# Query and key parts in DRAM scratch: three stored tiles each instead of five and three, and runs of 8 KB in the loads

## The diff under test

The scratch tensors are laid out as (part, feature, head, token), so that one partition of a load reads its eight heads as one run of 8 KB. Both q and k are stored as three tiles, 12 stores of 128 KB for each attention in place of 16. The eight products are ordered so that products 0 to 2 use q part 0, products 3 to 5 q part 1, and products 6 and 7 q part 2, each with k parts 0, 1, 2. A load of q reads one part with a broadcast over two or three products; a load of k reads two or three parts that lie side by side. A stack is still six loads and 2 MB, but the first, which takes 256 of the 512 columns, loads q product by product (eleven loads). The counts of the semaphores follow.

```diff
@@ -43,12 +43,18 @@
 ROW_RING = 32
 BIAS_RING = 6
 NEG = -1e30
-PARTS_Q = 5
-PARTS_K = 3
-
-STACK = [(0, 2, 0, 0), (2, 3, 1, 0), (5, 3, 2, 0)]
-PAIRS = [((q0 + j) % 3, (k0 + j) % 3) for _, n, q0, k0 in STACK for j in range(n)]
+PARTS = 3
+
+STACK = [(0, 3, 0), (3, 3, 1), (6, 2, 2)]
+PAIRS = [(q, j) for _, n, q in STACK for j in range(n)]
 EARLY = 2 * P
+
+
+def stack_count(c, attentions):
+
+    first = len(PAIRS) - len(STACK) if c == 0 and attentions else 0
+    return 16 * (2 * len(STACK) * attentions + first)
+
 
 ALU = mybir.AluOpType
 ACT = mybir.ActivationFunctionType
@@ -559,8 +565,8 @@
         freq = scratch[:, 5, 104:105]
 
 
-        q_dram = nc.dram_tensor("q_parts", (H, PARTS_Q, DH, S), BF16).ap()
-        k_dram = nc.dram_tensor("k_parts", (H, PARTS_K, DH, S), BF16).ap()
+        q_dram = nc.dram_tensor("q_parts", (PARTS, DH, H, S), BF16).ap()
+        k_dram = nc.dram_tensor("k_parts", (PARTS, DH, H, S), BF16).ap()
         spare = bias[:, 3, :, :].rearrange("p h k -> p (h k)")
         select = spare[:, 0:6 * P].bitcast(BF16).rearrange("p (e x m) -> p e x m", e=2, x=6)
         ident32 = spare[:, 6 * P:6 * P + 32]
@@ -700,17 +706,21 @@
         def stack(eng, s, l, c):
 
             a, hs = ATT[s, l], slice(c * HH, (c + 1) * HH)
-            eng.wait_ge(parts_out[2 * c], 16 * PARTS_Q * (a + 1))
-            eng.wait_ge(parts_out[2 * c + 1], 16 * PARTS_K * (a + 1))
+            eng.wait_ge(parts_out[2 * c], 16 * PARTS * (a + 1))
+            eng.wait_ge(parts_out[2 * c + 1], 16 * PARTS * (a + 1))
             if a:
                 eng.wait_ge(s_psum, groups_before(UNITS * (a - 1) + UNITS // 2 * (c + 1)))
             cols = slice(EARLY if a + c == 0 else 0, S)
-            for r, k, q0, k0 in STACK:
-                rows = slice(r * DH, (r + k) * DH)
-                eng.dma_start(qs[rows, hs, cols],
-                              q_dram[hs, q0:q0 + k, :, cols].rearrange("h p d t -> (p d) h t")).then_inc(stack_in[c], 16)
+            for r, n, q in STACK:
+                rows = slice(r * DH, (r + n) * DH)
+                if a + c == 0:
+                    for b in range(r, r + n):
+                        eng.dma_start(qs[b * DH:(b + 1) * DH, hs, cols], q_dram[q, :, hs, cols]).then_inc(stack_in[c], 16)
+                else:
+                    q_part = q_dram[q, :, hs, :].rearrange("d h t -> d (h t)")
+                    eng.dma_start(qs[rows, hs, :], q_part.unsqueeze(0).broadcast_to([n, *q_part.shape])).then_inc(stack_in[c], 16)
                 eng.dma_start(ks[rows, hs, cols],
-                              k_dram[hs, k0:k0 + k, :, cols].rearrange("h p d t -> (p d) h t")).then_inc(stack_in[c], 16)
+                              k_dram[0:n, :, hs, cols].rearrange("p d h t -> (p d) h t")).then_inc(stack_in[c], 16)
 
 
         @block.sync
@@ -754,12 +764,12 @@
                 a, c, is_k = ATT[s, l], i // 2, i % 2
                 hs = slice(c * HH, (c + 1) * HH)
                 if a:
-                    sp.wait_ge(stack_in[c], 96 * a)
+                    sp.wait_ge(stack_in[c], stack_count(c, a))
                 sp.wait_ge(lo_done, 4 * a + i + 1)
-                dram, n = (k_dram, PARTS_K) if is_k else (q_dram, PARTS_Q)
-                for j in range(n):
-                    sp.dma_start(dram[hs, j].rearrange("h d t -> h (d t)"),
-                                 parts[i][:, j % 3, :]).then_inc(parts_out[i], 16)
+                dram = k_dram if is_k else q_dram
+                for j in range(PARTS):
+                    sp.dma_start(dram[j, :, hs, :].rearrange("d h t -> h d t"),
+                                 parts[i][:, j, :]).then_inc(parts_out[i], 16)
 
             def store_part(s, i):
                 sp.wait_ge(ff_done, 2 * FFN[s, 2] + i + 1)
@@ -1102,7 +1112,7 @@
                 act.wait_ge(qk_psum, 4 * a + i + 1)
 
                 if a:
-                    act.wait_ge(parts_out[i], 16 * (PARTS_K if i % 2 else PARTS_Q) * a)
+                    act.wait_ge(parts_out[i], 16 * PARTS * a)
                 act.activation(parts[i][:, 0, :], dense_bank[QK_BANK[i]][:], ACT.Identity,
                                bias=bqk[l][:, i:i + 1]).then_inc(hi_done, 1)
 
@@ -1723,7 +1733,7 @@
                     pe.wait_ge(early_q_done, 4)
                     pe.wait_ge(early_k_done, 4)
                 if first == 2 * HH or first % UNITS in ((0, BATCH) if a == LAST_ATT else (0, UNITS // 2)) and first:
-                    pe.wait_ge(stack_in[hd // HH], 96 * (a + 1))
+                    pe.wait_ge(stack_in[hd // HH], stack_count(hd // HH, a + 1))
                 if g >= 2:
                     before, n_before = GROUPS[g - 2]
                     if unit(before)[1] == 0:
```

## The program it belongs to

```python
# block 0, and block 3 with attention_bias (4, 16, 512, 512) and src_mask
Q = (h @ Wq + bq).reshape(B, T, 16, 16).transpose(0, 2, 1, 3)
K = (h @ Wk + bk).reshape(B, T, 16, 16).transpose(0, 2, 1, 3)
scores = jnp.einsum('bhqd,bhkd->bhqk', Q, K) / np.sqrt(16)   # block 0: causal where
scores = jnp.einsum('bhqd,bhkd->bhqk', q / math.sqrt(16), k) + attention_bias
scores = jnp.where(src_mask, -jnp.inf, scores)
attn = softmax(scores); ctx = attn @ V; x + ctx @ Wo + bo; then the feed-forward
```

## The kernel as it stood

| what | value |
|---|---|
| median of 3 runs | 1067.31 us (1066.6 to 1068.29) |
| the profiled execution | 1064.49 us, span 1062.7 us |
| busy | PE 965.9 us (91%), DVE 660.3 (62%), ACT 674.6 (63%), POOL 397.7 (37%) |
| granted TensorE clock, mean | 0.989 |
| DMA | 154.78 MB, mean 146 GB/s, 118415 packets, 80988 of them under 2 KB |
| chain that ended last | PE 64%, DVE 14%, issue 7%, ACT 5%, POOL 4%, DMA 3%, SPq 2% (all of it L761) |
| DMA issues | bias x128, 512 KB, 4.6 us to landing; qs x30, 384 KB, 8.6 us; ks x30, 384 KB, 10.5 us; q_parts x80 and k_parts x48, 128 KB each |

### Profiler output for the unedited kernel

How to read it: one execution, slowest core, us unless ns; L and a number is a source line. 1 busy time by engine, 2 the same in 40 slices (tenths; PEclk the granted TensorE clock), 3 DMA queues, 4 the chain that set the end, 5 groups by cost and what they waited for, 6 DMA issues and landing times.

```text
span 1062.7 us, 21887 instructions
## 1 busy us (share of the span) xinstructions
PE 965.9 (91%) x7753; PEld 670.5 (63%) x7840; DVE 660.3 (62%) x1594; ACT 674.6 (63%) x1554; POOL 397.7 (37%) x651
## 2 busy tenths in 40 slices
PE   8687999898998999989999999998998969999888
PEld 6444657566666576566657576575676645757667
DVE  6687662837837748656863767748548755564651
ACT  4475575774776756757674756758847757475661
POOL 7501040202502951763120341725652057383601
PEclk9899999999999999999999999999999989999999
DMA  6888525134261654945726148685665686734510
GB/s 180 196 223 171 122 81 119 42 76 84 65 160 41 142 181 139 220 164 179 137 70 159 43 130 217 204 188 197 140 239 180 164 251 139 242 124 159 199 42 21
DMA packets 118415, 154.78 MB, mean 146 GB/s; under 512 B 13020, under 2 KB 80988, under 8 KB 118308
## 3 DMA queue, kind: packets, MB, share of 16 engines
q1 hardware_dynamic: 114196, 147.57, 51.6%
q0 software_dynamic: 1968, 3.97, 1.7%
q10 hardware_dynamic: 2144, 1.84, 0.5%
HBM read 134.47 MB, written 18.88 MB: 144 GB/s over the span
## 4 chain that ended last, share of the span: by engine, by line
PE 64%; DVE 14%; issue 7%; ACT 5%; POOL 4%; DMA 3%; SPq 2%; another core or an unknown queue 1%; ACTq 0%; DVEq 0%; POOLq 0%
PE bank L1631 13%; PE bank L1646 13%; PE bank L1760 11%; PE bank L1775 6%; PE bank L1587 4%; PE bank L1736 4%; DVE bias L1435 3%; DVE mrow L1425 3%; PE bank L1617 2%; SPq L761 2%; PE bank L1601 2%; DVE pT L1444 2%; PE bank L1740 2%; PE bank L1551 2%
## 5 line engine op out<-in xcount | busy, mean ns | idle before, releaser
L1066 ACT ACTIVATE bias<-bias,mrow 128x512 f32<-128x512 f32 x256 | 184.1, 719 | 181.5 <-DVE mrow L1435 180.0
L1435 DVE CUSTOM_DVE_ANT_0 bias<-bank,bias 128x512 f32<-128x512 f32 x256 | 175.0, 687 | 196.5 <-PE bank L1736 76.1
L1063 ACT ACTIVATE prob<-bank,mrow 128x128 f32<-128x128 f32 (+3 forms) x256 | 133.4, 526 | 146.4 <-DVE mrow L1425 145.1
L1026 POOL TENSOR_TENSOR bias<-bias,negmask 128x256 f32<-128x256 f32 x280 | 183.2, 685 | 95.3 <-DMA bias<-in_fside_Bx16xSxS 92.1
L1760 PE MATMUL bank<-ident,bias 128*128 128x128 f32 x1024 | 156.5, 276 | 29.3 <-ACT pT L1075 21.6
L1760 PEld LDWEIGHTS bank<-ident,bias 128*128 128x128 f32 x1024 | 124.2, 142 | 89.7 <-ACT bias L1066 35.5
L1425 DVE TENSOR_REDUCE mrow<-bank 128x1 f32<-128x512 f32 (+3 forms) x176 | 111.3, 636 | 96.5 <-PE bank L1743 95.8
L1631 PE MATMUL bank<-hT,w 128*128 128x512 f32 x352 | 165.0, 599 | 0.0
L1646 PE MATMUL bank<-w,gT 128*128 128x256 f32 x704 | 159.3, 381 | 0.0
L993 POOL TENSOR_TENSOR norm_rows_t<-norm_rows_t,minus_half 128x4 f32<-128x4 f32 x23 | 23.9, 1037 | 346.6 <-DVE norm_rows_t L1289 346.5
L1444 DVE COPY pT<-bank 128x512 f32<-128x512 f32 (+1 forms) x216 | 143.5, 664 | 10.7 <-PE bank L1760 10.3
(11 more groups left out here) (181 smaller groups left out, 1201.3 us busy)
## 6 DMA issues: line engine op xcount, KB each, us to landing
bias<-in_fside_Bx16xSxS SPq DMA_DIRECT2D x128, 512.0 KB, 4.6
w<-in_L_cond_W SPq DMA_DIRECT2D x16, 1024.0 KB, 5.4
qs<-q_parts SPq DMA_DIRECT2D x30, 384.0 KB, 8.6
ks<-k_parts SPq DMA_DIRECT2D x30, 384.0 KB, 10.5
q_parts<-parts SPq DMA_DIRECT2D x80, 128.0 KB
k_parts<-parts SPq DMA_DIRECT2D x48, 128.0 KB
w<-in_L_cond_Wi SPq DMA_DIRECT2D x4, 1024.0 KB, 5.1
w<-in_L_cond_Wo SPq DMA_DIRECT2D x4, 1024.0 KB, 5.5
```

The costliest lines, as they stand in the source:

```text
L1026: pool.tensor_tensor(b_n, b_n, negmask[:, t, keys], ALU.add).then_inc(masked, 1)
L1063: act.activation(prob_of(U), score_bank[g % 2][:, i * n:(i + 1) * n], ACT.Exp, bias=mrow[:, U % ROW_RING:U % ROW_RING + 1], accum_out=rsum ...
L1066: act.activation(prob_of(U), prob_of(U), ACT.Exp, scale=-1.0, bias=mrow[:, U % ROW_RING:U % ROW_RING + 1], accum_out=rsum[:, U % ROW_RING: ...
L1435: v.tensor_tensor_reduce(out=prob_of(U), in0=score_bank[g % 2][:], in1=prob_of(U), scale=-1.0, scalar=3e38, op0=ALU.add, op1=ALU.min, accu ...
```

## A guess before measuring

The prediction took SyncE's queue as the bound where the change acts. Gains of 5.5, 2.4 and 2 us sum to 9.9 us, less one: 1067.3 - 8.9 = 1058.4 us, range 1051 to 1066.

## Timing with the edit

The edit cost 4.3% of the run time.

The kernel after takes 1113.45 us median (1110.23 to 1115.01) against 1067.8 us before: ratio 1.0431, 95% interval 1.039 to 1.0472, slower by 4.3%. The profiled execution took 1110.23 us, with a span of 1108.4 us.

A forecast was written before the change was run, and what follows sets the result against it.

The forecast's parts named there:

- SyncE's queue bounds the kernel where the change acts: SyncE issues part moves and biased attentions' bias loads in order; two store bursts, 11.24 and 9.76 us, delay the next bias load.
- 5.5 was forecast: At 436 us, store burst right behind a stack: 5.5 us off, from faster draining, fewer store bytes and two issue slots fewer.
- 2.4 was: At 852 us, store burst of 9.76 us: a quarter off, 2.4 us, for six stores in place of eight.
- no stack stands ahead at 852 us: At the 852 us store burst, no stack was taken to be queued ahead, so only a quarter of 9.76 us was counted.
- 8 KB runs make the engines drain a stack at 290 GB/s, 3.0 us sooner: Stack loads: at about 290 GB/s instead of 205, 2.1 MB drains in 7.2 us, not 10.2.
- The forecast's worst case: Stack loads: 48 rows spread worse or reads collide; stack 3 us later, six bias places lose 1 us each; 1073 us; slower 0.10.
- Fewer stores shorten the bursts: Store bursts, eight stores to six: two fewer of 131 KB give 1.3 us, two issue slots of 0.65 us the same again.
- 9.9 us in all, 8.9 kept: Whole kernel: gains at two bursts and bias waits sum to 9.9 us, less one that the next wait takes back.
- the forecast 2 us from shorter bias waits: Away from the two bursts, where VectorE stood behind full queues: shorter bias waits give some further 2 us.

## Review

### Why the prediction was wrong

In what follows a stack is the set of loads, 2 MB, that brings the stored q and k parts of half the heads back from scratch, and a burst is the set of stores that puts them there.

The main cause: a q load of the changed kernel reads its source as (2 or 3 copies) x (16 rows) x (8 KB), and such a load runs on few of the 16 DMA engines. Behind a lone stack the DMA share is 0.19, 3/16, at 75 GB/s for 8 us, where the kernel before keeps a share over 1 until the stack has all but landed. What is queued behind a stack for all sixteen engines waits for those few: at five places of the chain of waits, bias loads kept the kernel waiting for 21 to 27 us. The bias load behind the stack at 640 us took 26.4 us to land, and the same load 13.6 in the kernel before; the one at 362 us took 24.3 against 11.4. DMA went from 3% to 13% of the chain. With nothing changed but the q loads made one by one, 16 rows each, the kernel took 1062.64 us in place of 1113.45. With five tiles and no broadcast, but a gap of one row that left 2 or 3 as the outermost count, it took 1123.66 us; without the gap, 1062.0 us. Series of 3 us or more at a share near 0.19 stand in the two slow kernels, 15 and 14 of them, and in none of the fast ones. So it is the outermost count of the load and not the broadcast as such, not the repeated reads and not the long runs.

That the loads with 3 in front run on three engines and those with 2 on two is read from this case's traces, for these forms of load. The share of 0.19 is three engines; and behind the stack at 640 us, once it falls, it is 0.13 at 49 GB/s, which is two of sixteen (window in us, its length, granted clock, share, GB/s):

```profile
667.00:668.00 1.00, 0.50 0.19 58
668.00:669.00 1.00, 0.50 0.13 49
669.00:670.00 1.00, 0.50 0.13 49
```

The semaphore increments in the traces say the same. The loads of a stack made 96 in the kernel before and in the one with the new order of scratch alone, 16 for each of the six with 32 or 48 rows outermost, and 59 in the changed kernel and in the one with the gap. If the three k loads make 48 of these, as in the kernel before, the 11 that are left fit 3 + 3 + 2 engines with one more for each load. The stores bear out the one more: the outermost count of their destination is 8, each makes 9 increments, in all these kernels, and while a burst alone drains (136 to 140 us in the changed kernel) the share is 0.51, eight of sixteen.

Step by step:

- *SyncE's queue bounds the kernel where the change acts, with a store burst of 11.24 us at 436 us on the chain and one of 9.76 us at 852 us.* The bursts were on the chain, and the queue time that they could give back was forecast well in sum: with q loaded one by one they take 6.38 and 6.07 us, and the bias load behind the first was issued 12.39 us after the stack's first load (444.17 - 431.78), not 16.05 (447.45 - 431.40). That is 3.66 us at the first, where 5.5 was forecast, and 3.69 at the second, where 2.4 was: 7.35 us in all against 7.9, the two errors nearly cancelling. That this queue time is kernel time was not borne out. The kernel with the new order of scratch alone gave back only about 2.2 us in the same two places (15.12 us in place of 16.05, and a burst of 8.44 in place of 9.76) and was as fast, 1062.0 us against 1062.64. One reading was wrong as well, that no stack stands ahead at 852 us: in the kernel before, one was issued 11 us earlier, with four bias loads between (SyncE's queue before, below), and in the changed kernel this burst, too, became longer, 12.05 us.

```profile
840.43 0.33 SPq L710 DMA_DIRECT2D qs<-q_parts  x1
...
843.90 0.47 SPq L712 DMA_DIRECT2D ks<-k_parts  x1
844.42 3.63 SPq L698 DMA_DIRECT2D bias<-in_fside_Bx16xSxS  x4
```

- *8 KB runs make the engines drain a stack at 290 GB/s, 3.0 us sooner.* This step failed, in two ways. The error that decided the outcome: it took the transfer rate from the run length and counted bytes and issues, and never asked over how many engines the new form of a load is spread. The forecast's worst case had the right subject, 48 long rows spread unevenly, but priced it at 1 us for each of six places, where a bias load behind a stack lost 12.8 us; loads of 48 rows made 16 increments each and kept the share at 1.05 (114 to 118 us, new order of scratch alone), and it was those with the 3 in front that sat at 0.19. The smaller error is the size: with the new order of scratch alone, all sixteen engines and 8 KB runs, a lone stack drained about 1 us sooner (some 11 us after its first issue, not 12), not 3.0, at 234 GB/s in its second window of 4 us where the kernel before had 222. The time fell by about 6 us, ratio 0.9942 (0.9921 to 0.9962). A mean of 290 GB/s over a stack was never seen.
- *Fewer stores shorten the bursts.* Right for a burst with nothing ahead (3.70 us against 5.05), wrong for one behind a slow stack: 18.29 us against 11.24, as the stores were held back while the share sat at 0.26, behind loads that by the counts above three engines still had to finish; with the q loads made one by one it took 6.38 us. As a term of the time it bought nothing that these runs show: the kernel with three tiles and q loaded one by one took 1062.64 us, the one with five tiles 1062.0. The former also issues eleven loads for a stack in place of six, and its lone stack drained at 131 GB/s at a full share in one window and took about 14 us, not 11. Whether the loads of 16 rows or the three reads of each part slow it wasn't tried, so what two stores fewer are worth by themselves stays open.
- *9.9 us in all, 8.9 kept.* With q loaded one by one the time fell by about 5 us, ratio 0.995 (0.9929 to 0.9972), so the sum was nearly twice too large as well. Which of the waits gave these 5 us, and whether the forecast 2 us from shorter bias waits are among them, the runs don't separate.

Why 46 us and not more: the slow stacks run in all eight attentions, but up to 327 us, with six of them gone, the changed kernel was 0.3 us behind. A stack is asked for well ahead of its use, so its own lateness cost next to nothing there. It costs when bias loads, which are fetched just in time, stand behind it: by 1004 us the lag was 45.9 us. A part of it is TensorE's clock: after 352 us the mean granted clock was 0.96, not 0.99, and TensorE's busy time rose from 655.28 to 665.69 us for the same matmuls. In the stretch of 655 to 670 us the engine stood idle for a bias load, 5.99 us busy of 15, and the granted clock was 0.81 in the mean: it stood at 1.00 up to 664 us and at 0.50 from 665 to 674 us.

### What to carry to other kernels

When a load is rewritten, read its dimensions from the outside in before its bytes: here a broadcast, or an unmerged dimension, of 3 in front put a transfer of 384 KB on three engines (share 0.19, 59 increments for a stack in place of 96), and what was queued behind it paid more than the load itself (12.8 us for the bias load behind the stack at 640 us). In these traces this was a DMA share that sat at 0.19 or 0.13, 3 or 2 times 1/16, while someone waited for DMA; the mean share that fell (45.3% against 51.6%) beside a chain in which DMA rose (13% against 3%) said the same from afar. Two ways out were measured: several loads with 16 rows outermost (1062.64 us), and a scratch laid out so that the dimensions merge into 32 or 48 rows (1062.0 us).

### What the runs showed of the hardware

- One DMA engine carried about 25 GB/s with 8 KB runs when three ran alone (75 GB/s at a share of 0.19), and also when all sixteen loaded the bias, 128 rows in runs of 2 KB (402 GB/s at a share of 1.05, 110 to 114 us in the changed kernel). But the sixteen loaded a stack, 32 or 48 rows at a time, at 222 GB/s in 1 KB runs and 234 GB/s in 8 KB runs, about 14 to 15 GB/s each, and in loads of 16 rows for q it fell to 131 GB/s at a full share. So it is neither the engines' own pace nor, in the main, the run length that holds a stack back. In these cases of sixteen engines the rate fell with the rows that a load fills (402 GB/s for 128, 222 and 234 for 32 or 48, 131 where q went 16 at a time); that they are the reason wasn't tried.
- The 128 KB stores of the parts, with an outermost count of 8, ran on about eight engines (share 0.51 from 136 to 140 us in the changed kernel) and made 9 increments each in all six kernels.
- Fewer packets bought little: the new order of scratch alone has 91536 packets against 118415 and is 0.6% faster.
- Loads on three engines delayed a load on sixteen, as the bias load is by its 16 increments: behind the stack at 640 us it took 26.37 us in the kernel after, and the same load took 26.15 us in the one with the gap and 13.6 us in the kernel before.
